# Transposes ahead of the value matmuls in three query tiles of four

### What does this kernel compute?

```python
q = input_embeds @ Wq.T + bq
k = input_embeds @ Wk.T + bk
v = input_embeds @ Wv.T + bv
...
q, k = _apply_rope(q, k)
scale = 1.0 / math.sqrt(HEAD_SIZE)
scores = jnp.einsum('bhqd,bhkd->bhqk', q, k) * scale
attn = jax.nn.softmax(scores, axis=-1)
out = jnp.einsum('bhqk,bhkd->bhqd', attn, v)
...
return out @ Wo.T + bo
```

### What was edited?

In the loop over the query tiles, TensorE's transposes of tile k move from the end of the tile to a place right behind the scores of tile k+2, ahead of the value matmuls; in tiles 0, 4, 8 and 12 they come behind the value matmuls. In all tiles they are now ahead of the projections. VectorE's and ScalarE's lists are as before.

```diff
                     if not last or k < 14:
                         pe.wait_ge(A.p_ready, it * 16 + k + 1)
                         sc(it, k + 2)
+                    if k % 4 != 0:
+                        A.transposes(pe, it, k)
                     if not first or k > 4:
                         A.values(pe, it, k, v_in, 1)
+                    if k % 4 == 0:
+                        A.transposes(pe, it, k)
                     if k < 8 and not last:
                         project(pe, it + 1, k)
                     if k in (8, 9) and not first:
...
                     if k in (13, 14):
                         out_project(it, 0, k - 13, None if last else it * 8 + 16)
-                    A.transposes(pe, it, k)
             each_pair(pe, body)
```

### Where does the old version spend its time?

How to read it: one execution, slowest core, us unless ns; L and a number is a source line. 1 busy time by engine, 2 the same in 40 slices (tenths; PEclk the granted TensorE clock), 3 DMA queues, 4 the chain that set the end, 5 groups by cost and what they waited for, 6 DMA issues and landing times. The chain is left out here.

```text
span 1818.5 us, 31321 instructions
## 1 busy us (share of the span) xinstructions
PE 1627.8 (90%) x9250; PEld 1335.1 (73%) x9250; DVE 1542.5 (85%) x2528; ACT 1190.9 (65%) x2186; POOL 451.6 (25%) x350
## 2 busy tenths in 40 slices
PE   5788898989467997689999999999999999967997
PEld 4566666666356885568888888888888888856786
DVE  6788888888577998279999999999999999866886
ACT  2788888888334553457777777777777777724453
POOL 4000000000023543233232233333323233022553
PEclk9899999999779998889999999999999999969999
DMA  3211111110303454623333333232333333003452
GB/s 129 79 27 33 29 30 32 28 34 27 83 27 52 86 88 109 220 70 70 81 69 81 81 81 81 60 66 58 69 81 69 81 81 81 1 27 42 82 86 61
DMA packets 88667, 121.46 MB, mean 67 GB/s; under 512 B 8849, under 2 KB 65425, under 8 KB 88498
## 3 DMA queue, kind: packets, MB, share of 16 engines
q1 hardware_dynamic: 87330, 116.69, 28.7%
q10 hardware_dynamic: 1296, 4.26, 0.8%
HBM read 52.23 MB, written 16.12 MB: 38 GB/s over the span
## 5 line engine op out<-in xcount | busy, mean ns | idle before, releaser
L242 ACT ACTIVATE ab_PTh<-PS 128x512 fp32r<-128x512 f32 x512 | 278.8, 596 | 213.2 <-PE PS L196 213.2
L248 DVE TENSOR_TENSOR ab_PTl<-PS,ab_PTh 128x512 fp32r<-128x512 f32 x512 | 329.5, 686 | 30.1 <-ACT ab_PTh L242 19.8
L222 DVE TENSOR_REDUCE ab_nmax<-PS 128x1 f32<-128x1024 f32 x256 | 311.4, 1216 | 30.9 <-PE PS L184 30.8
L228 ACT ACTIVATE ab_probs<-PS,ab_nmax 128x1024 f32<-128x1024 f32 x256 | 286.6, 1120 | 2.6 <-DVE ab_nmax L222 2.6
L196 PE MATMUL PS<-ident,ab_probs 128*128 128x128 f32 x2048 | 266.6, 273 | 0.1
L196 PEld LDWEIGHTS PS<-ident,ab_probs 128*128 128x128 f32 x2048 | 237.6, 141 | 28.0 <-issue 1.1
L248 DVE TENSOR_TENSOR aa_PTl<-PS,aa_PTh 128x512 fp32r<-128x512 f32 (+3 forms) x384 | 203.9, 553 | 38.6 <-ACT aa_PTh L242 29.3
L182 PE MATMUL PS<-ab_K,ab_QS 128*128 128x512 f32 x512 | 223.9, 437 | 13.3 <-PEq L1020 12.5
L196 PE MATMUL PS<-ident,aa_probs 128*128 128x128 f32 x1152 | 192.3, 280 | 31.9 <-DVE aa_PTl L248 31.9
L184 PE MATMUL PS<-ab_K,ab_QS 128*128 128x512 f32 x512 | 202.5, 395 | 0.0
L222 DVE TENSOR_REDUCE aa_nmax<-PS 128x1 f32<-128x128 f32 (+7 forms) x256 | 192.6, 752 | 11.0 <-PE PS L186 9.7
(11 more groups left out here) (185 smaller groups left out, 3206.0 us busy)
## 6 DMA issues: line engine op xcount, KB each, us to landing
e_cw<-cw SPq DMA_DIRECT2D x16, 1024.0 KB, 15.8
ab_K<-ab_rh SPq DMA_DIRECT2D x64, 256.0 KB, 4.9
ab_K<-ab_T SPq DMA_DIRECT2D x64, 256.0 KB, 5.1
ab_QS<-ab_rh SPq DMA_DIRECT2D x32, 256.0 KB, 2.9
ab_QS<-ab_T SPq DMA_DIRECT2D x32, 256.0 KB, 3.7
ab_VS<-v_b SPq DMA_DIRECT2D x16, 512.0 KB, 3.9
e_raw<-in_f_w SPq DMA_DIRECT2D x20, 384.0 KB, 16.0
aa_QS<-qk_a SPq DMA_DIRECT2D x64, 64.0 KB
```

The source lines that it names most:

```text
L222: nc.vector.tensor_reduce(nmax[:, k % 4:k % 4 + 1], src, AX.X, ALU.max, negate=True).then_inc(A.max_ready, 1)
L228: nc.scalar.activation(prob[k % 2][:, 0:w], flat(bank(k))[:, 0:w], ACT.Exp, bias=nmax[:, k % 4:k % 4 + 1], scale=1.0, **kw).then_inc(A.p_r ...
L242: nc.scalar.activation(part(k, PTh, a, b), src(m, a, b), ACT.Copy).then_inc(A.ph_ready, 1)
L248: nc.vector.tensor_tensor(part(k, PTl, a, b), src(m, a, b), part(k, PTh, a, b), ALU.subtract).then_inc(A.pl_ready, 1)
```

### What were the times without the change?

| | before |
|---|---|
| time, median of 3 runs | 1817.94 us (1816.5 to 1821.09) |
| span of the profiled execution | 1818.5 us |
| TensorE busy | 1627.8 us (90%) |
| VectorE busy | 1542.5 us (85%) |
| ScalarE busy | 1190.9 us (65%) |
| GpSimd busy | 451.6 us (25%) |

### Did it help?

The kernel now needs 10.0% more time.

| | before | after |
|---|---|---|
| time, median | 1818.14 us (4 runs) | 1999.72 us (1996.78 to 2007.11, 4 runs) |
| ratio | | 1.1004, 95% interval 1.098 to 1.1028 |
| span of the profiled execution | 1818.5 us | 1995.0 us |

A forecast was written before the change was run, and what follows sets the result against it. TensorE was taken to bound the second attention, busy 640 of 640 us. Losses of about 95, 60 and 15 us sum to 170 us, giving 1985 us (range 1925 to 2040), with chance of slower 0.93.

The forecast's parts named there:

- the ring of the projections: Projecting tiles of the second attention: transposes, projections, rotation and low parts wait in a circle, about 4.3 us against 3.19.
- The projections of queries and keys: Six of eight projecting tiles, in 15 pairs of heads, take about 4.3 us against 3.19: about 95 us.
- The output projections: Three of four output-projecting tiles, in 16 pairs, take about 5.0 us against some 3.6: about 60 us.
- The changes between the two orders: Where tiles switch order of transposes and value matmuls, scores, values and transposes queue up: perhaps 15 us more.
- The strongest other side: Score matmul's 0.08 us gap after transposes is hidden, VectorE absorbing the waits: 20 us over 256 tiles, 1798 us; faster 0.03.

### Why was the prediction right, and which terms it mis-sized?

**The mechanism.** The prediction was that almost nothing could be won, since TensorE was busy for 640 of 640 us and loses no instruction, and that the new order closes a ring: TensorE's projection last in the tile, VectorE's rotation of its result behind it, the low parts (what rounding leaves of the transposed probabilities) behind the rotation in VectorE's fixed order, TensorE's next transposes behind the low parts, whose bank they need. This is the main cause of the 181.6 us. Putting the low parts ahead of the rotation and the addition in VectorE's list, with TensorE's list as changed, took 1829.98 us; putting all projections ahead of the transposes, with VectorE's list as it was, took 1829.59. Either cut gives back 170 us of the 182.

The Trainium skill, Perfetto Trace Analysis, section Tensor Engine Instruction, says of VectorE and ScalarE that they are "strict FIFO". The trace of the changed kernel agrees: the high parts of one tile were done at 1223.04, and the low parts, which needed nothing more than these, started at 1224.50 behind a rotation that had itself idled for 1.01 us.

The same page of the Trainium skill, section Optimization Strategy, says that a gap that repeats on the engine that should be saturated can mean too few buffers for the next tile. Here a gap of 0.51 to 1.08 us repeats before the transposes, which wait for one of two banks; but with the same two banks it all but goes when VectorE's list is reordered (7.1 us of it between 1000 and 1500 us, against 113.2), so here the order was the cause.

**The forecast.** 1985 us (1925 to 2040) was forecast, 1999.72 measured: 167 us of loss against 182. The sum came near in part by luck, since its terms missed in opposite directions. They were also added up low: the ring of the projections as written comes to 4.36 us, which is 105 us over 90 tiles and not 95, and 5.0 us against 3.6 in 48 tiles is 67 and not 60; as written the terms give 187 us.

**The projections of queries and keys, forecast at 95 us, measured at 80.** With these projections alone put back ahead of the transposes the loop took 903.7 us, against 983.7 in the changed kernel (one run). The count was right: six tiles of a pair of heads (1, 2, 3, 5, 6, 7) wait. The ring was put at 4.3 us and measures 4.09 in the steady tiles. Rotation to low parts was taken as 0.85 us from the trace of before, where the first high part, and not the rotation, ended last (about 1202.90, an estimate from its start at 1202.30 and the usual 0.60, against 1202.81); it is 0.67 (1223.83 to 1224.50) where the high parts are already there. The hand-over from projection to rotation was taken as 0.23 us, the distance that the output projections show; behind the projection's recorded end it is 0.04.

**The output projections, forecast at 60 us, measured at about 90.** This is the step that failed: in the same run, with only the output projections late, the loop took 89 us more than with all projections ahead of the transposes (903.7 against 814.4). The ring itself was right: 5.0 us was forecast, 5.01 us measured between the transposes of tiles 9 and 10 (1249.04 and 1254.05). What it was set against, and the number of tiles, were wrong: the prediction took 3.6 us before, in three of the four tiles that carry an output projection (tile 8, whose transposes come late, is the likely fourth). Between the same two transposes it was 2.72 us before (1218.43 to 1221.15). For the wait falls in the tile after the output projection, so that all four (tiles 8, 9, 13 and 14) have one, in tiles 9, 10, 14 and 15; two of these, 10 and 15, carry no output projection and took only 2.72 us. By the distance of first scores, tile 10 grew from 2.72 to 4.20 us, tile 9 from 3.60 to 5.09, and tiles 14 and 15 by as much: about 1.48 us four times in a pair, but twice in the first, whose tiles 8 and 9 carry none. That is 62 times, about 92 us.

**The changes between the two orders, forecast at 15 us.** With either cut of the ring 11 us remain (ratios 1.0049 and 1.0057 to before). In the kernel with the projections ahead of the transposes the loop itself, first to last maximum, is 814.4 us against 807.0 before: with the 80 and the 89 us this makes up the loop's 176.7. Some short waits of transposes are left in it (4.6 us between 1000 and 1500 us, against none before); the rest was not followed up. In the kernel with VectorE's list reordered, tile 13 takes 4.08 us (first scores at 1234.65 and 1238.73) against 3.59 before: its transposes come close behind those of tile 12, which are late. In 16 pairs that is 8 us of the 11. The changed kernel has the same: tile 13 takes 4.10 us.

**The strongest other side.** It was that the late start of the second score matmul after the transposes (about 0.08 us a tile) would be hidden, for 1798 us. It only moved: after the change the second value matmul follows the first by 0.31 us (1222.16 to 1222.47) where others follow by 0.23.

**Reading busy time.** TensorE's busy time rose by 62 us with the same work. The transposes alone have 37 us of it (266.6 to 303.9): eight that wait between their halves are recorded as 1.25 us instead of 1.04. The rest was not followed up. The Trainium skill, Perfetto Trace Analysis, section Identifying the Most-Contended Engine, says that matmul busy share does not measure the distance from the engine's limit, and that weight-load busy share is better; here weight loads fell from 73% to 66% of the span and matmuls only from 90% to 85%, which agrees.

### What carries over to other kernels?

When work is moved later on one engine, look at what stands behind its reader on the engine that reads it: an engine that works its list in order passes the delay on to everything behind, also to work whose operands are ready. Follow that list until it comes back to the engine that was changed, and add up the ring; where it is longer than the tile, the excess is paid in every tile that has it. Set the ring against the very stretch in which its wait falls, which may be the next tile and not the one that carries the moved work.

### What did the runs show of the hardware?

The gap of about 0.08 us belongs, in these traces, to the step from 128-column to 512-column matmuls: 0.31 us from the first to the second matmul behind transposes, against 0.23 otherwise, for scores before (1215.62 to 1215.93) and for value matmuls after (1222.16 to 1222.47). Scores behind an output projection, of 128 columns too, show it as well (1251.87 to 1252.18 after). The change moved it and did not save it.
